# Multiplications of the identity into an unread bank, in the norms and at the head of four stages

### Which function is being tuned?

```python
x = token_patches(x)                     # (16, 250, 256)
x = x + taylor_attention(norm(x))        # layer 0, RMS-scaled norm
x = x + top1_experts(norm(x))            # router logits = norm(x) @ Wg
x = x + recurrent_mix(norm(x))           # layer 1, a decaying scan over time
x = x + quantised_mlp(norm(x))           # scales from the largest absolute value
x = x + softmax_attention(norm(x))       # layer 2
x = x + grouped_experts(norm(x))         # 16 experts, router as above
x = x + convolution(norm(x))             # layer 3
x = x + top2_experts(norm(x))            # 8 experts, router as above

def norm(x, eps=1e-05):
    return (x - mean(x, -1)) / sqrt(var(x, -1) + eps)
```

### What does the change do?

A helper multiplies the 128x128 identity by itself into a bank that nothing reads. TensorE's stream gets 12 such multiplications at the start of every norm, 4 ahead of the waits of every later unit, and 4 behind the last unit's transposes; and 12 at the start of the softmax attention, the Taylor attention, the first part of the quantised MLP and the recurrent mix. In these four the target is a bank of the stage that is overwritten before it is read. The other engines' streams are untouched, and the multiplications wait for nothing.

```diff
+def keep_busy(nc, ident, out, n):
+
+    for _ in range(n):
+        nc.tensor.matmul(out, ident[:], ident[:], start=True, stop=True)
+
 def layer_norm(core, name, xT, ...):
         turned = [L.ps(f"turned{s}", [P, KC, BANK]) for s in range(2)]
+        unread = L.ps("unread", [P, P])
...
                 for u in range(NU):
+                    keep_busy(nc, ident, unread[:], 4 if u else 12)
                     if FIRST:
                         pe.wait_ge(dve_normed, u + 1)
                         pe.nop(nofuse=True)
...
                             logits_of(u - 1)
                         if u >= 2:
                             logits.turn_back(nc, pe, ident, u - 2)
+                keep_busy(nc, ident, unread[:], 4)
                 if logits is not None:
                     logits_of(NU - 1)
...
 # softmax attention
             def _(pe):
+                keep_busy(nc, core.ident, side_ps[:].rearrange("p a b -> p (a b)")[:, 0:P], 12)
...
 # Taylor attention
             def _(pe):
+                keep_busy(nc, core.ident, qk_ps[:].rearrange("p a b -> p (a b)")[:, 0:P], 12)
...
 # quantised MLP, first part
                     def _(pe):
+                        keep_busy(nc, core.ident, g_ps[0][:, 0, 0:P], 12)
                         sx.on_pe(pe, turned_ps, spread_ps)
...
 # recurrent mix
             def _(pe):
+                keep_busy(nc, core.ident, side[0][:].rearrange("p a b -> p (a b)")[:, 0:P], 12)
```

### What does the profiler show before the change?

How to read it: one execution, slowest core, us unless ns; L and a number is a source line. 1 busy time by engine, 2 the same in 40 slices (tenths; PEclk the granted TensorE clock), 3 DMA queues, 4 the chain that set the end, 5 groups by cost and what they waited for, 6 DMA issues and landing times. The chain is left out here.

```text
span 3427.0 us, 59994 instructions
## 1 busy us (share of the span) xinstructions
PE 2968.7 (87%) x20300; PEld 2125.0 (62%) x20301; DVE 1775.0 (52%) x3150; ACT 1349.5 (39%) x2240; POOL 944.4 (28%) x1053
## 2 busy tenths in 40 slices
PE   8798674999999598887898879899999885999997
PEld 6565553677776443366565545566666334999996
DVE  5444335788888639754455547144455755111111
ACT  3454243445454439532334334333333111333442
POOL 0102364666666100002222213100000751333332
PEclk9898795999999799997999989999999897999998
DMA  2001452000000000000000000000000313666665
GB/s 99 16 0 37 135 161 69 2 2 2 2 2 2 28 0 0 0 0 16 1 0 0 0 4 9 6 9 9 9 11 4 123 44 127 183 184 181 177 181 154
DMA packets 68315, 170.59 MB, mean 50 GB/s; under 512 B 11167, under 2 KB 42865, under 8 KB 57750
## 3 DMA queue, kind: packets, MB, share of 16 engines
q1 hardware_dynamic: 50901, 139.96, 12.2%
q0 software_dynamic: 17280, 28.85, 4.5%
HBM read 138.81 MB, written 34.06 MB: 50 GB/s over the span
## 5 line engine op out<-in xcount | busy, mean ns | idle before, releaser
L914 DVE SCALAR_TENSOR_TENSOR h<-f2ex_y_ps,f_sel,h 125x256 f32 x512 | 212.2, 477 | 281.8 <-PE f2ex_y_ps L872 281.2
L1467 PEld LDWEIGHTS f3ex_hid_ps<-f3ex_xT,f3ex_w_now 128*128 128x128 f32 x2240 | 263.2, 194 | 5.3 <-issue 1.8
L1467 PE MATMUL f3ex_hid_ps<-f3ex_xT,f3ex_w_now 128*128 128x128 f32 x2240 | 263.8, 277 | 1.2 <-DVE f3ex_xT L1508 0.7
L1479 PE MATMUL f3ex_y_ps<-f3w_w,f3ex_hidT 128*128 x1120 | 253.2, 380 | 0.0
L860 PE MATMUL f2ex_hid_ps<-f_xT,f2ex_w 128*128 x512 | 226.8, 586 | 9.2 <-DMA f2ex_w<-in_f_w_dram 9.2
L872 PE MATMUL f2ex_y_ps<-f2ex_w,f2ex_hid 128*125 128x256 f32 x1024 | 231.5, 380 | 0.0
L872 PEld LDWEIGHTS f2ex_y_ps<-f2ex_w,f2ex_hid 128*125 128x125 f32 x1024 | 192.0, 188 | 54.8 <-ACT f2ex_hid L897 29.4
L1479 PEld LDWEIGHTS f3ex_y_ps<-f3w_w,f3ex_hidT 128*128 128x128 f32 x1120 | 207.9, 191 | 24.9
L1551 ACT ACTIVATE f3ex_hidT<-f3ex_hid_ps,f_b 128x128 f32<-128x128 f32 x560 | 155.8, 375 | 153.9 <-PE f3ex_hid_ps L1467 153.5
L3477 DVE COPY_PREDICATED m_a<-m_inside,m_a_ps 128x1024 f32<-128x1024 int32 x128 | 193.9, 1578 | 39.6 <-PE m_a_ps L3253 39.6
L1445 POOL DMA_INDIRECT f_y_rows<-f3ex_y,f_target x70 | 111.0, 1585 | 313.0 <-DVE f3ex_y L1526 310.0
(11 more groups left out here) (622 smaller groups left out, 6490.0 us busy)
## 6 DMA issues: line engine op xcount, KB each, us to landing
f3ex_w_now<-in_f_w_dram SPq DMA_DIRECT2D x70, 1024.0 KB
f0ex_w_now<-in_f_w_dram SPq DMA_DIRECT2D x40, 256.0 KB, 3.0
f3w_w<-in_f_w_dram SPq DMA_DIRECT2D x1, 8192.0 KB, 40.3
f2ex_w<-in_f_w_dram SPq DMA_DIRECT2D x32, 128.0 KB, 2.1
f_x_rows<-f0p_keep SPq DMA_DIRECT2D x1, 4000.0 KB
m1ln_got<-f_y_rows SPq DMA_DIRECT2D x8, 500.0 KB
f_y_rows<-h SPq DMA_DIRECT2D x1, 4000.0 KB
f_x_rows<-f3p_keep SPq DMA_DIRECT2D x1, 4000.0 KB
```

Source lines behind the costliest of these rows:

```text
L914: ins = nc.vector.scalar_tensor_tensor(out=mine, in0=y, scalar=weight, in1=mine, op0=ALU.mult, op1=ALU.add)
L1467: ins = nc.tensor.matmul(hid_ps[at % 2][m // PER][:, m % PER, :], w1_now[:, at % W1_DEEP, k * F + m * P:k * F + (m + 1) * P], xT[:, at % 2 ...
L1479: ins = nc.tensor.matmul(y_ps[s][:], hidT[:, s, m, :], w2_sb[:, ds(e, 1), m * C:(m + 1) * C].rearrange("p a f -> p (a f)"), start=(m == 0) ...
```

### How fast was the old version?

| | before |
|---|---|
| median of 3 runs | 3417.71 us (3415.71 to 3419.62) |
| the profiled execution's own time | 3428.81 us |
| its span | 3427.0 us |
| granted TensorE clock, mean over the span | 0.926 of full |
| PE busy | 2968.7 us (87%), 20300 instructions |
| PEld busy | 2125.0 us (62%) |
| DVE busy | 1775.0 us (52%) |
| ACT busy | 1349.5 us (39%) |
| POOL busy | 944.4 us (28%) |

### What was predicted before the run?

The prediction took TensorE to bound the router norms, and waits for other engines with half-clock bursts to bound other norms and heads. Net +7.5 us and -14.5 us sum to -7 us: 3411 us, between 3401 and 3423.

### Faster or slower?

The edit hardly moved the run time (+0.48%).

| | before | after |
|---|---|---|
| median, 5 runs each | 3419.62 us (3415.71 to 3425.98) | 3439.36 us (3437.51 to 3440.51) |
| ratio to before, 95% interval | | 1.0048 (1.0036 to 1.0059) |
| span of the profiled execution | 3427.0 us | 3437.6 us |
| granted clock, mean over the span | 0.926 | 0.944 |
| PE busy, instructions | 2968.7 us, 20300 | 3025.2 us, 21012 |

The change makes the kernel slower by 0.48%, some 16 us by the ratio (the medians are 19.7 us apart), although TensorE's granted clock is higher. It adds 712 instructions, two for each of 356 multiplications: 44 in each of seven norms and 12 at each of four heads. The norm ahead of the convolution is made elsewhere and has none.

The account below looks back on a forecast made before the run.

Parts of the forecast that it names:

- the router norms are bound by TensorE and pay for every added microsecond: Three norms with a router: TensorE is the limit, 3.31 us per unit, so 32 added multiplications per norm lie on the path.
- one multiplication costs 0.13 us at full clock and 0.23 us at half, as a transpose of that shape: All added work: one multiplication was priced by the transposes, near in shape, at about 0.13 us full, 0.23 us half clock.
- the softmax head: Head of the softmax attention: with the clock up, 1.7 us gained on each of three projections, 5 us.
- The price of the router norms: Three norms with a router: added multiplications cost 4.2 us each, 12.5 us in three; a warm start returns 5 us, net +7.5 us.
- twelve at the start of a norm fit into the idle time: Start of a norm: twelve at half clock take 2.8 us and fit, free, into 10.67 us of idle time.
- the head of the quantised MLP: Start of the quantised MLP: with the clock up there, a gain of 1 us.
- a norm and a head start at full clock when TensorE is kept busy ahead of them: Norm starts and heads: a raised clock speeds the first bursts; a router norm's first 16 transposes gain about 1.5 us.
- the gains add up to 19.5 us: Whole kernel: 5 us from warm starts in router norms, 14.5 us from the heads and the four norms without a router.
- The Taylor head: Head of the Taylor attention, shorter than the softmax head: with the clock up, a gain of 2.5 us.
- The mix's head: Start of the recurrent mix, whose wait is longer: with the clock up, a gain of 2.5 us.
- the norms without a router: Four norms where VectorE or ScalarE sets the pace: a gain of about 3.5 us in all.

### Why the prediction failed: one added multiplication costs twice what it was priced at

The kernel became slower by 0.48%, where a gain of 0.2% was forecast, and the main cause is the groups of 4 multiplications in the three norms that also compute a router's logits. TensorE has no idle time there. Each group lengthened a unit from 3.31 us to 4.25 us; with 8 groups in each of three norms that is 22.5 us. With these groups taken out and all the rest kept, the kernel took 3413.4 us, 0.27% less than the kernel before; with these groups alone it took 3443.7 us, 0.60% more. The forecast had seen that these norms pay, and had priced it at 12.5 us; the price was wrong.

**That the router norms are bound by TensorE and pay for every added microsecond: right.** The mechanism was named with its place and count (32 multiplications per norm). The profile of the kernel after shows no idle time between transposes, multiplications, logits and turning back, as before.

**That one multiplication costs 0.13 us at full clock and 0.23 us at half, as a transpose of that shape: wrong by a factor of two, and this is the step that failed.** Measured, 24 instructions for twelve multiplications take 2.92 us at full clock and 5.30 to 5.46 us at half: 0.24 and 0.45 us each. A float32 multiplication is two instructions in this profile and a transpose is one. The rows of the kernel before showed it: the softmax head's projection makes four multiplications in the source, and its row says x8; a norm's unit makes eight transposes, and its row says x8. With the operation exchanged for a transpose of the same size the unit took 3.74 us instead of 4.25, and the kernel 3417.0 us, 0.22% below the kernel before, with number and place of the added operations unchanged. The price of the router norms was forecast as 12.5 us and is 22.5. With the transposes, which cost what the forecast had assumed, the kernel as a whole came out near the forecast as well, 7.5 us (3 to 12) faster where 7 were forecast; that the sum fits so closely is in part luck, since the clock came up in fewer places than assumed. The Trainium skill, FP8 and Floating Point Precision, section TensorE Precision Notes, counts "4 passes through PE array" for true FP32; no row here shows passes. The rows show two instructions for a multiplication and one for a transpose, and twice the time.

**That twelve at the start of a norm fit into the idle time: wrong, for the same reason.** They take 5.3 us at half clock, not 2.8. The 10.67 us of idle time were read as room, "part of it the change of blocks"; most of it is, and the room behind the change is 3.4 us. Twelve at 2.8 us would have fitted, and the twelve transposes did, with 0.64 us to spare; at 5.3 us the transposes of the first norm started 1.7 us late, without having waited. By the same count (idle time and added work ahead of the first transposes, against the idle time before) six of the seven norms start 0.8 to 2.0 us late, 8.2 us together; the seventh, whose wait was 27 us, does not. At the head of the quantised MLP, where the scale of the quantisation hangs on a transpose of TensorE, the twelve come before that transpose: it started 8.9 us after the start of the norm's last transposes where it had been 5.5 us, a loss where a gain of 1 us was forecast. With transposes as filler, 6.3 us.

**That a norm and a head start at full clock when TensorE is kept busy ahead of them: right in the main.** In the kernel before, the window of the softmax head has a granted clock of 0.50, its level of 1.2 GHz, behind 4.85 us without work; with the twelve it is 1.00, 2.4 GHz, and each of the three projections takes 1.9 to 2.0 us instead of 3.7. From the first projection to the first score it is 7.55 us instead of 12.38: 4.8 us won, 5 were forecast. The first 16 transposes of a router norm take 1.87 us instead of 3.48. It fails where the operand comes long after the twelve, in the norm ahead of the mix: 9.12 us of idle time follow them there, and the first eight transposes take 1.93 us, at half clock, as before. The Trainium skill, TensorE: Matmul & The Clock Gate, section Part 1, has the slow clock as the default state and says that activity releases it; the trace agrees, with 0.50 behind the 4.85 us of idle time and 1.00 behind the twelve.

**That the gains add up to 19.5 us: too much.** All of the change but the router groups brought 0.27% (0.15 to 0.39%), about 9 us. The late starts alone, 8.2 us in the norms and 3.4 us at the MLP's head by the profile of the kernel after, are as large as the 10.5 us that are missing, and they are in the main the doubled price once more; no run took them out by themselves. Counted from their own first transposes, the router norms gave about what was forecast (5.2 us by the first profile of the kernel before, 5.5 by the second). The softmax head did too, less the 1.1 us by which its norm started late.

Elsewhere less came than was forecast. The Taylor head starts 1.2 us later than before and its first scores come 0.7 us earlier, where 2.5 were forecast. The quantised MLP, from its norm's first transposes to its last part, takes 1.5 us longer, and the products of its last part take 86.0 to 86.2 us in all four kernels that have the twelves, where they took 84.6 us in the three profiles without them; why its clock comes up later was not tried. The mix's head is 3.9 us shorter from its first product to the start of its scan, but no gain of the whole stage can be told from its spread: 594.4 us with the change, 596.3 and 592.3 us in two profiles of the kernel before. And groups of 4 in the norms without a router add nothing that the times show: without any groups of 4 the kernel took 3415.2 us, with them in those norms 3413.4, both 0.27% below the kernel before. By one profile of each, these four norms are 1.3 to 2.0 us shorter with the groups and other stages longer by as much.

**What stays open.** Why the groups of 4 shorten four norms in the profile and not the kernel was not tried. How the 9 us divide over the eleven places of the twelves was read from single profiles, which differ by 3 to 4 us in a stage for the same kernel, and not tried one by one. Fillers that are transposes and stand only at the starts were not tried either.

### What carries over to other kernels?

Price an added TensorE operation by an instruction of the same operation and type, and compare the x count of its row with the count in the source before taking the row's time for one operation. Filler that keeps the clock up is free only where the engine really waits: leave it out wherever the timeline shows no idle time in brackets, and size it by the room from the opening of the block to the first operand, not by the idle time in the row, which spans the change of blocks (3.4 of 10.67 us here). The gain of a warm clock lies in the first products of a chain (4.8 us at one head here), so place filler ahead of those, and not ahead of something that the chain itself needs. A transpose of the identity is the cheaper filler, half the time of a multiplication here, though its shorter burst brought up the clock in fewer places.

### What did the runs show of the hardware?

- A 128x128 float32 multiplication is two instructions, 0.24 us at the full clock and 0.45 us at half; a transpose of the same size is one, 0.12 to 0.13 and 0.23 us.
- In the first norm of the kernel before TensorE has nothing but transposes, and its clock came up among them: eight took 1.90 us at 125.00 us and 1.05 us at 127.38 us, where the granted clock is 1.00.
- The same program got its clock in different places in two executions: at about 300 us one fell to half and the other kept full clock, with the same work before it (0.50 against 1.00 granted from 302 to 306 us). The Taylor stage differed by 3.0 us and the recurrent mix by 4.0 us. A gain of that size in one stage can't be read from one pair of profiles. Over 19 executions the kernel before took 3412.7 to 3429.1 us, with a mean granted clock of 0.933 in the fastest and 0.926 in the slowest. The Trainium skill, TensorE: Matmul & The Clock Gate, section Part 1, says that the moment of the change of clock varies between runs of one kernel; these two profiles agree.
- Full clock over more of the time is no gain by itself: the granted clock rose from 0.926 to 0.944 in the kernel that was slower.
